# Second expert product with the weights stationary in fp32, embedding rows fetched by DMA, router weights spread by DMA, and new orders on every engine

## The chip, the cores and the metric

The kernel runs on one core of one Trainium2 chip. The metric is the device time of one execution in microseconds, taken as the median of several runs. Before the change it is 456.68 us (three runs, 455.52 to 457.79). The kernel is one program for five engines: TensorE (PE in the profile; its weight loads are PEld), VectorE (DVE), ScalarE (ACT), GpSimd (POOL) and SyncE (SP, which only issues transfers here).

## The reference

64 sequences of 128 tokens pass through five stages. D is 64, and H is the running activation [64, 128, 64].

```
h = tok(x)                    # pe = emb_table[pos_index(x)]; normalised over the sequence axis;
                              # h_n = pe @ W_in.T; rel = equal tokens, lower triangle, columns summed to 1;
                              # h = rel.T @ h_n + b
h = h + rnn(layernorm(h))     # batch of 64, hidden 64; hn = tanh(xp_t + h @ W_hh.T), scan over the leading axis
h = h + moe8(layernorm(h))    # softmax of 8 logits, the two largest kept as cw;
                              # sum over e of cw[e] * (gelu(x @ W1[e] + b1[e]) @ W2[e] + b2[e]), hidden 128
h = h + attn(layernorm(h))    # softmax(x x.T / 8) @ x for each sequence
h = h + moe32(layernorm(h))   # argmax of 32 logits; relu(relu(x @ W1 + b1) @ W2 + b2), hidden 16
```

The position index is (length - t) where the token is not 0, and row 0 of the table where it is 0.

## The kernel before

The 64 sequences are worked in NG = 16 groups of GS = 4 sequences: 512 tokens each (GT), H as 128 partitions (time) by 256 columns (4 sequences of 64). Two pipelines follow one another. `front` does tokens, RNN and the eight experts; `back` does attention and the 32 experts. Every engine has its own function `front(i)` and `back(i)`, a hand-written list of `step(work, group, ...)`: in round i a step works on group i minus some lag, so one round holds work of five or six groups. `run` writes the first rounds out, loops over the middle ones, and writes the last out; before the change it is called once for `front` and once for `back`. Each engine executes its list strictly in order, and semaphores tie the lists together.

What the change touches, in the order in which a group meets it:

- **Positions.** `pos_h` is computed on DVE, stored to DRAM and loaded back for all partitions as `pos_b`; `one_hot` (DVE, L966 and L967) makes a one-hot matrix of it, `embed` (PE, L589, L590) multiplies the table with it, `pe_squares` and `pe_out` (ACT) take the norm and the copy, `scale_w_in` (POOL) makes a scaled weight per sequence, `project` (PE, L596) and `gather` (PE, L606, L607) follow, with `hn_out` and `hn_low` (L982) splitting into two fp16 halves.
- **RNN.** `turn_x1` (PE, L615) turns four sequences one by one to 64 partitions; `rnn_input` (L634) is two matmuls of 64 rows, 64 output partitions and 256 columns in fp32; four dependent `rnn_step`s (L623) alternate with `tanh` on ACT.
- **Experts.** `up(m, e)` (L678, L679) writes 512 columns; `gelu` (ACT, L489) makes `hT`. `down(m, e)` (L691, L706) has the tokens stationary and the weights moving, 64 columns: experts with even e in fp32, 4 matmuls; experts with odd e in three fp16 products, 12 matmuls, for which ACT makes `hTh` (`hidden_high`, L495) and DVE `hTl` (`hidden_low`, L1102). The bias goes in first as a matmul of 512 columns (L691). `weigh` (DVE, L1113) multiplies a pair of experts with the router weights `CW`, and `expert_sum` (POOL, L378 and L380) adds each half to H, eight additions of 256 columns per group.
- **Between the pipelines.** `front` ends on each engine before its `back` begins. On DVE, `prepare_first_bias` and `prepare_second_bias` stand behind `back(0)` and `back(1)`.

PSUM has eight banks. `ps_up` and `ps_dn` have two each, and `down` of pair p waits for `prod_rdy` of pair p-2; `up` of expert e waits for `gelu` of expert e-2.

## Time and profile before

| | |
|---|---|
| median of 3 runs | 456.68 us |
| profiled execution, span from its first to its last instruction | 460.0 us |
| PE busy | 394.2 us (86%), 4208 matmul records |
| DVE busy | 393.2 us (85%) |
| ACT busy | 326.7 us (71%) |
| POOL busy | 307.2 us (67%) |
| mean granted TensorE clock | 0.931 of 2.4 GHz |
| data moved | 10.77 MB, 23 GB/s over the span |

The profile lists no time of its own for the profiled execution beside its span; 460.0 us is 3.3 us above the median, and there is no larger part outside it to account for. Busy means that an instruction of the engine was in execution. Matmuls overlap, so the time that one takes from the next is read from start to start, not from its duration. The granted clock is 1.00 at 2.4 GHz and 0.50 at 1.2 GHz.

### The profile page before, as it was taken

To read this page: it belongs to the slowest core of one execution; us is meant where nothing else is said; L and a number is where in the kernel's file an instruction comes from. 1 tells how busy PE (TensorE), PEld (TensorE's weight loads), DVE (VectorE), ACT (ScalarE), POOL (GpSimd) and SP (SyncE) were. 2 spreads that over 40 slices of the span, in tenths; PEclk is the share of its full clock that TensorE was granted. 3 is DMA by queue.
4 is the path that set the end of the run, shared out by engine and by line. 5 is a ranking of instruction groups with operands and counts; after the bars stand their busy time and mean duration, and the time that the engine had idled before them with its cause. 6 is when DMAs were issued, how large, how long until landed. Compare 5 with 4: busy or idle time off the path is not lost.

```text
span 460.0 us, 14562 instructions
## 1 busy us (share of the span) xinstructions
PE 394.2 (86%) x4208; PEld 292.8 (64%) x4208; DVE 393.2 (85%) x1558; ACT 326.7 (71%) x803; POOL 307.2 (67%) x530
## 2 busy tenths in 40 slices
PE   0238999999999999999999999854589999999996
PEld 0125577676677676767667767633477778777764
DVE  4386679999969999999996989986348999999995
ACT  1134689889869888988985978833447888887763
POOL 5376338766847866866784775774676788878731
PEclk9999999999869999999996999985558999999999
DMA  1733332000000000000000000000000000000011
GB/s 45 225 93 94 101 105 70 3 0 0 0 0 0 0 0 0 0 0 0 0 0 0 0 2 2 2 2 0 0 0 2 14 11 23 23 12 23 14 36 36
DMA packets 13787, 10.77 MB, mean 23 GB/s; under 512 B 9344, under 2 KB 11584, under 8 KB 13632
## 3 DMA queue, kind: packets, MB, share of 16 engines
q1 hardware_dynamic: 13760, 10.45, 8.1%
q8 instruction: 13, 0.21, 0.2%
q14 instruction: 14, 0.11, 0.1%
HBM read 8.33 MB, written 2.11 MB: 23 GB/s over the span
## 4 chain that ended last, share of the span: by engine, by line
PE 43%; DVE 29%; issue 14%; ACT 5%; POOL 3%; DMA 2%; DVEq 2%; POOLq 0%; SPq 0%; ACTq 0%
PE ps_dn L706 5%; PE ps_t L753 5%; DVE hTl L1102 4%; PE ps_x L820 4%; PE ps_t L760 4%; DVE prod L1113 3%; DVE graph L973 3%; PE ps_t L746 2%; ACT x L438 2%; PE ps_xp L623 2%; DMA W<-weights 2%; PE ps_dn L805 2%; PE ps_up L678 2%; PE ps_dn L691 2%; PE ps_up L679 1%
## 5 line engine op out<-in xcount | busy, mean ns | idle before, releaser
L489 ACT ACTIVATE hT<-ps_up,W 128x512 f32<-128x512 f32 x128 | 85.6, 680 | 6.6 <-PE ps_up L679 5.4
L378 POOL TENSOR_TENSOR H<-H,prod 128x256 f32 (+1 forms) x64 | 52.1, 814 | 45.8 <-DVE prod L1113 42.8
L706 PEld LDWEIGHTS ps_dn<-W,hT 128*128 128x128 f32 x512 | 69.1, 197 | 5.6 <-ACT hT L489 0.6
L706 PE MATMUL ps_dn<-W,hT 128*128 128x64 f32 x512 | 66.0, 273 | 0.0
L380 POOL TENSOR_TENSOR H<-H,prod 128x256 f32 (+1 forms) x64 | 51.7, 807 | 8.3 <-POOL H L378 3.3
L678 PE MATMUL ps_up<-XS,w_hi 128*128 (+1 forms) x128 | 51.5, 402 | 0.8 <-ACT hT L489 0.8
L679 PE MATMUL ps_up<-XS,w_lo 128*128 (+1 forms) x128 | 51.3, 401 | 0.0
L1113 DVE TENSOR_TENSOR prod<-ps_dn,CW 128x512 f32<-128x512 f32 x64 | 43.7, 683 | 3.2 <-PE ps_dn L706 1.8
L1102 DVE TENSOR_TENSOR hTl<-hT,hTh 128x512 f16<-128x512 f32 x64 | 45.6, 713 | 0.7 <-ACT hTh L495 0.6
L495 ACT ACTIVATE hTh<-hT 128x512 f16<-128x512 f32 x64 | 40.3, 630 | 1.5
L438 ACT ACTIVATE x<-H,nmr_att,rstd_att 128x64 f32 (+1 forms) x64 | 22.9, 429 | 18.7 <-POOL nmr_att L370 9.5
L473 ACT ACTIVATE state<-ps_xp,rnn_bias 128x64 f32<-128x64 f32 x64 | 19.8, 310 | 22.1 <-PE ps_xp L623 20.9
L691 PE MATMUL ps_dn<-b_parts,ones 96*128 96x512 bf16 x64 | 25.2, 393 | 7.7 <-DVE prod L1113 7.6
L623 PEld LDWEIGHTS ps_xp<-state,whh_bd 128*128 128x128 f32 x128 | 23.5, 219 | 12.6 <-issue 9.8
L706 PE MATMUL ps_dn<-w_hi,hTh 128*128 128x64 f16 x256 | 30.3, 196 | 0.6 <-DVE hTl L1102 0.6
L706 PEld LDWEIGHTS ps_dn<-w_hi,hTh 128*128 128x128 f16 x256 | 24.4, 100 | 9.2 <-DVE hTl L1102 1.5
L706 PE MATMUL ps_dn<-w_hi,hTl 128*128 128x64 f16 x256 | 30.2, 196 | 0.0
L706 PE MATMUL ps_dn<-w_lo,hTh 128*128 128x64 f16 x256 | 30.2, 196 | 0.0
L447 ACT ACTIVATE pe_sq<-ps_t 64x128 f32<-64x128 f32 x64 | 16.4, 263 | 18.5 <-PE ps_t L590 18.4
L438 ACT ACTIVATE x<-H,nmr_rnn,rstd_rnn 128x64 f32 (+1 forms) x64 | 23.0, 433 | 8.8 <-POOL nmr_rnn L370 8.8
L623 PE MATMUL ps_xp<-state,whh_bd 128*128 128x64 f32 x128 | 28.4, 308 | 0.4 <-ACT state L473 0.4
L706 PEld LDWEIGHTS ps_dn<-w_lo,hTh 128*128 128x128 f16 x256 | 23.7, 100 | 7.7 <-issue 1.1
(226 smaller groups left out, 1366.5 us busy)
## 6 DMA issues: line engine op xcount, KB each, us to landing
tok_b<-tok SPq DMA_DIRECT2D x16, 256.0 KB, 2.9
pos_b<-pos_scratch SPq DMA_DIRECT2D x16, 128.0 KB, 3.2
out<-H SPq DMA_DIRECT2D x16, 128.0 KB, 2.0
W<-weights SPq DMA_DIRECT2D x1, 1740.0 KB, 8.8
W<-weights SPq DMA_DIRECT2D x1, 161.0 KB, 2.3
tok_i<-tok SPq DMA_DIRECT2D x1, 32.0 KB, 2.1
tok_ci<-tok_cols SPq DMA_DIRECT2D x1, 32.0 KB, 2.0
emb_last<-emb_tail SPq DMA_DIRECT2D x1, 24.0 KB, 2.1
```

Of the source, the lines that this page charges most:

```text
L378: pool.tensor_tensor(Hg3(m), Hg3(m), prod[:, k, :, 0, :], ALU.add).then_inc(sum_a, 1)
L380: pool.tensor_tensor(Hg3(m), Hg3(m), prod[:, k, :, 1, :], ALU.add).then_inc(sum_b, 1)
L438: last = act.activation(dst[:, s, 0:D], Hg(g)[:, s * D:(s + 1) * D], ACT.Identity, bias=nmr[k][:, s:s + 1], scale=rstd[k][:, s:s + 1])
L489: act.activation(hT[:, e % 4, :], ps_up[e % 2][:, :], ACT.Gelu, bias=w("b1")[:, e:e + 1], scale=1.0 / WS).then_inc(gelu_rdy, 1)
L495: act.activation(hTh[:, e // 2 % 2, :], hT[:, e % 4, :], ACT.Copy).then_inc(high_rdy, 1)
L623: pe.matmul(ps_xp[:, k * HALF:(k + 1) * HALF], whh_bd[:, :], state[:, prev, :], start=False, stop=True, skip_group_check=True).then_inc(st ...
L678: pe.matmul(ps_up[e % 2][:, :], w1_hi[:, e * H1:(e + 1) * H1], xs, start=True, stop=False)
L679: pe.matmul(ps_up[e % 2][:, :], w1_lo[:, e * H1:(e + 1) * H1], xs, start=False, stop=True).then_inc(up_mm, 1)
L691: pe.matmul(ps_dn[p % 2][:, :], ones3[:, :], b2_parts[:, 2 * p * D:(2 * p + 2) * D].unsqueeze(1).broadcast_to([96, GS, 2 * D]), start=True ...
L706: last = pe.matmul(ps_dn[p % 2][:, c:c + D], hid[:, s * T:(s + 1) * T], wgt, start=False, stop=True, skip_group_check=True)
L1102: dve.tensor_tensor(hTl[:, e // 2 % 2, :], hT[:, e % 4, :], hTh[:, e // 2 % 2, :], ALU.subtract).then_inc(low_rdy, 1)
L1113: dve.tensor_tensor(prod[:, p % 2, :, :, :], ps_dn[p % 2][:, :].rearrange("p (s k d) -> p s k d", s=GS, k=2), cw.unsqueeze(3).broadcast_to ...
```

## The change

- **Positions** (`stage_windows`, `hand_over` on SP, `norms`, `gather`, `project` on PE). The table is reversed on the host; DVE splits it and its squares into parts, which go to DRAM once as rows of 320 half-precision values. SP reads from `start_row` where a sequence begins (four register loads per group), fetches 128 consecutive rows per sequence into `stage`, and copies them into `win` when PE has finished the group before. PE then takes squared norms with 12 matmuls of one column, gathers with the table part stationary (64 output partitions, two sequences at once), and projects two sequences per matmul with a block-diagonal `w_in`. `one_hot`, `embed`, `pe_squares`, `pe_out`, `hn_out`, `hn_low` and the scaled weights go.
- **RNN.** `turn_x1` turns two sequences at once to 128 partitions; `rnn_input` is four matmuls of 128 columns with a block-diagonal `w_ih`.
- **Experts.** `down(m, p)` is two fp32 matmuls for a pair: the weights of each expert are stationary (128 rows, 64 columns), all 512 tokens move, one expert writes partitions 0 to 63 and the other 64 to 127. `hidden_high`, `hidden_low`, the fp16 parts and the bias matmul go. The product is now transposed, so the router weights must lie along the columns: PE turns `CW` (`turn_weights`), ACT copies it (`cw_out`), SP stores it (`store_weights`) and loads it back with four transfers that repeat it over 64 partitions (`spread_weights`, `CWB`). `weigh` adds the bias and multiplies. POOL adds pairs (three additions of 512 columns per group), and PE folds the two halves and turns back with four fp32 matmuls against `fold` (`fold_pairs`); DVE adds the result to H (`add_experts`).
- **Orders.** All lists are new. `run` lets `back(0)` begin beside the last rounds of `front` on PE, DVE and POOL; on ACT it begins behind `front`. The two bias preparations of DVE stand in its first rounds, those of POOL ahead of its first round, and ACT issues two of the weight transfers. In `back` PE's `second` lags six rounds instead of five, and POOL's `finish` eight instead of seven.

The core of the diff:

```diff
-            def down(m, e):
...
-                    pe.matmul(ps_dn[p % 2][:, :], ones3[:, :],
-                              b2_parts[:, 2 * p * D:(2 * p + 2) * D].unsqueeze(1).broadcast_to([96, GS, 2 * D]),
-                              start=True, stop=False, skip_group_check=True)
...
+            def down(m, p):
...
+                if after_first(m) or p > 1:
+                    pe.wait_ge(prod_rdy, m * 4 + (p - 1))
+                pe.wait_ge(gelu_rdy, m * 8 + (2 * p + 2))
+                for h in range(2):
+                    e = 2 * p + h
+                    last = pe.matmul(ps_dn[p % 2][h * D:(h + 1) * D, :], w("w2")[:, e * D:(e + 1) * D],
+                                     hT[:, e % 4, :], start=True, stop=True, skip_group_check=True)
                 last.then_inc(dn_mm, 1)
 
+            def turn_weights(r):
...
+                pe.wait_ge(sm_steps, (r + 1) * SM_STEPS)
+                pe.transpose(ps_x[0:GS * E1, 0:T], CW[:, :], ident[:, :]).then_inc(cwT_mm, 1)
+
+            def fold_pairs(m):
...
+                pe.wait_ge(sum_rdy, m * 3 + 3)
+                for s in range(GS):
+                    last = pe.matmul(ps_x[:, s * D:(s + 1) * D], both[:, s * T:(s + 1) * T], fold[:, :],
+                                     start=True, stop=True)
+                last.then_inc(fold_mm, 1)
```

```diff
+            def hand_over(g):
...
+                hold(sp, ss_mm, g)
+                hold(sp, gath_mm, g)
+                sp.dma_start(win[:, :, :].rearrange("p s c -> p (s c)"), slot(g)).then_inc(win_ld, 16)
+                sp.dma_start(mask_g[:, :], mask_c[:, bass.ts(g, GS)]).then_inc(win_ld, 16)
+
+            def store_weights(g):
+
+                hold(sp, cwT_rdy, g + 1)
+                sp.dma_start(cw_dram[g].rearrange("h p s t -> (h p s) t"), cwT[:, :]).then_inc(cw_st, 16)
+
+            def spread_weights(g):
+
+                hold(sp, cw_st, g * 16 + 16)
+                for q in range(2):
+                    if after_first(g):
+                        hold(sp, prod_rdy, g * 4 + (2 * q - 2))
+                    for h in range(2):
+                        rows = cw_dram[g, h, 2 * q:2 * q + 2].rearrange("p s t -> (p s t)")
+                        sp.dma_start(CWB[h * D:(h + 1) * D, 2 * q:2 * q + 2, :].rearrange("d p t -> d (p t)"),
+                                     rows.partition_broadcast(D)).then_inc(cw_ld[q], 16)
...
+            def front(i):
+                step(spread_weights, i - 7)
+                step(hand_over, i - 2)
+                step(stage_windows, i - 1)
+                step(store_weights, i - 6)
+                step(load_tokens, i)
```

```diff
             def weigh(m, p):
 
...
+                hold(dve, cw_ld[p // 2], m * 32 + 32)
+                dve.wait_ge(dn_mm, m * 4 + (p + 1))
...
+                dve.scalar_tensor_tensor(out=prod[:, p, :], in0=ps_dn[p % 2][:, :], scalar=w("b2c")[:, p:p + 1],
+                                         in1=CWB[:, p, :], op0=ALU.add, op1=ALU.mult).then_inc(prod_rdy, 1)
...
-            run(pe, back, 5)
+            run(pe, front, 5, back, 6, 3)
```

How this stands in the instruction streams. First TensorE in a middle round of `front`, before the change: one pair of experts, from its bias matmul on. `W` is the fp32 weight tile, `w_hi`, `w_lo`, `hTh`, `hTl` are the fp16 parts.

```order
L691 MATMUL ps_dn<-b_parts,ones 128x512
L706 MATMUL ps_dn<-W,hT 128x64 x4
L678 MATMUL ps_up<-XS,w_hi 128x512
L679 MATMUL ps_up<-XS,w_lo 128x512
L706 MATMUL ps_dn<-w_hi,hTh 128x64
L706 MATMUL ps_dn<-w_lo,hTh 128x64
L706 MATMUL ps_dn<-w_hi,hTl 128x64
```

After the change, the second half of a round of the first written-out ones (`L708` is `rnn_input`, `L695` an `rnn_step`, `L783` the turned router weights, `L758` and `L759` the first expert product):

```order
L772 MATMUL ps_dn<-hT,W 64x512 x2
L708 MATMUL ps_xp<-x1T,W 64x2x64 x4
L695 MATMUL ps_xp<-state,whh_bd 128x64
L772 MATMUL ps_dn<-hT,W 64x512 x2
L695 MATMUL ps_xp<-state,whh_bd 128x64
L783 MATMUL ps_x<-ident,CW 32x128
L758 MATMUL ps_up<-XS,w_hi 128x512
L759 MATMUL ps_up<-XS,w_lo 128x512
```

A pair was 17 matmuls with 64 or 512 moving columns, and is two with 512; the two stand side by side, and no VectorE result stands between `gelu` and them.

Second, VectorE between the two pipelines, before the change: behind the last two products of `front` come the statistics of attention and then the bias preparation (`part`, `own`, `f_pick`).

```order
L1113 TENSOR_TENSOR prod<-ps_dn,CW 128x512 x2
L942 BN_STATS bn_att<-H 128x6 x4
L948 BN_AGGR mv_att<-bn_att 128x2 x4
L913 TENSOR_SCALAR W<-W 96x512
L914 TENSOR_TENSOR part<-W,own 96x512
L915 TENSOR_SCALAR own<-own 32x512
L916 CAST f_pick<-part 96x512
```

After the change, at the same place:

```order
L1051 BN_STATS bn_att<-H 128x6 x4
L1057 BN_AGGR mv_att<-bn_att 128x2 x4
L1220 TENSOR_TENSOR H<-ps_x,H 128x256
L1215 SCALAR_TENSOR_TENSOR prod<-ps_dn,W,CWB 128x512 x4
L1051 BN_STATS bn_att<-H 128x6 x4
L1057 BN_AGGR mv_att<-bn_att 128x2 x4
```

The first group's attention statistics now stand ahead of the last group's four products, and the bias preparation is gone from here.

Third, SyncE in its loop after the change, from the router weights of one group to the embedding rows of another (before the change the loop held two transfers, `tok_b` and `pos_b`; ISA rows compute addresses and waits):

```order
L341 DMA CWB<-cw_scratch 64x1024
L341 ISA
L341 DMA CWB<-cw_scratch 64x1024
L243 ISA x2
L325 ISA
L325 DMA win<-stage 128x1280
L326 ISA
L326 DMA mask_g<-mask_c 128x4
L243 ISA x2
L313 ISA
L313 TENSOR_LOAD start_row
```

Four such `TENSOR_LOAD`s with their transfers follow, then the store of the turned weights and `tok_b`: twelve transfers per round where there were two.

## Rows read from the trace of the kernel before

**Rows 1.** Stages: stretch, length, busy us (instructions) of PE PEld DVE ACT POOL, clock, DMA, GB/s.
```profile
0.00:32.50 32.50, 5.51 (x22) 2.96 (x23) 18.33 (x59) 6.08 (x25) 17.15 (x40) 1.00 0.42 124
32.50:72.46 39.96, 37.40 (x283) 25.71 (x284) 27.91 (x132) 26.93 (x83) 21.13 (x36) 1.00 0.35 100
72.46:271.77 199.31, 188.51 (x1959) 140.71 (x1956) 187.46 (x743) 167.74 (x436) 141.36 (x229) 0.95 0.01 2
271.77:315.45 43.68, 31.32 (x351) 23.52 (x351) 40.14 (x118) 28.53 (x57) 30.52 (x40) 0.92 0.01 2
315.45:429.36 113.91, 105.46 (x1203) 81.84 (x1204) 93.88 (x435) 80.99 (x175) 85.28 (x169) 0.85 0.04 11
429.36:460.00 30.64, 26.01 (x399) 18.08 (x397) 25.44 (x76) 16.41 (x31) 11.72 (x20) 0.97 0.13 32
```

**Rows 2.** The same view: a round with the lower clock, and one of the steady rounds.
```profile
121.53:141.27 19.74, 19.07 (x162) 13.88 (x161) 15.21 (x64) 14.22 (x38) 11.88 (x20) 0.74 0.00 0
205.43:221.45 16.02, 15.03 (x165) 11.24 (x164) 15.79 (x63) 14.04 (x38) 11.80 (x20) 1.00 0.00 0
```

**Rows 3.** PE in order of time: start us, us, instruction; the RNN input and its successor.
```profile
192.67 0.65 PE L634 MATMUL ps_xp<-x1T,W 64*64 64x256 f32 x4
...
193.25 0.43 PE L623 MATMUL ps_xp<-state,whh_bd 128*128 128x64 f32 x2
```

**Rows 4.** PE in order of time: bias and even expert; odd expert; turning and projecting.
```profile
198.31 0.39 PE L691 MATMUL ps_dn<-b_parts,ones 96*128 96x512 bf16 x1
...
198.54 1.00 PE L706 MATMUL ps_dn<-W,hT 128*128 128x64 f32 x8
...
199.38 0.39 PE L623 MATMUL ps_xp<-state,whh_bd 128*128 128x64 f32 x2
...
200.24 0.19 PE L706 MATMUL ps_dn<-w_hi,hTh 128*128 128x64 f16 x1
...
200.56 0.19 PE L706 MATMUL ps_dn<-w_hi,hTl 128*128 128x64 f16 x1
...
203.94 0.60 PE L615 MATMUL ps_x<-ident,x 128*64 128x128 f32 x4
...
204.47 1.10 PE L596 MATMUL ps_t<-w_in_n,peT 64*128 64x64 f32 x8
```

**Rows 5.** Groups of VectorE: busy us, mean ns of one, idle time before it.
```profile
L1102 DVE TENSOR_TENSOR hTl<-hT,hTh 128x512 f16<-128x512 f32 x64 | 45.6, 713 | 0.7 <-ACT hTh L495 0.6
...
L1113 DVE TENSOR_TENSOR prod<-ps_dn,CW 128x512 f32<-128x512 f32 x64 | 43.7, 683 | 3.2 <-PE ps_dn L706 1.8 <-POOL H L380 0.9
...
L982 DVE SCALAR_TENSOR_TENSOR hn_lo<-ps_t,hn_hi 128x256 f16<-128x256 f32 x16 | 6.7, 418 | 3.1 <-ACT hn_hi L460 3.1
```

**Rows 6.** VectorE's long small operation, and GpSimd in the same time.
```profile
219.91 1.25 DVE L1037 SCALAR_TENSOR_TENSOR rest<-pick,ldiff 128x32 f32<-128x32 f32 x1
...
219.82 0.61 POOL L390 TENSOR_TENSOR w_in_n<-W,pe_rn 64x256 f32<-64x256 f32 x1
...
220.40 0.72 POOL L378 TENSOR_TENSOR H<-H,prod 128x256 f32 x1
```

**Rows 7.** Groups of GpSimd: additions of 256 and of 512 columns.
```profile
L380 POOL TENSOR_TENSOR H<-H,prod 128x256 f32 x44 | 35.9, 816 | 6.7 <-POOL H L378 3.3
...
L348 POOL TENSOR_TENSOR f_lo<-W,f_hi 128x512 f16<-128x512 f32 x1 | 1.1, 1086 | 0.1
```

**Rows 8.** SyncE in order of time: one transfer being issued.
```profile
20.14 0.34 SPq L287 DMA_DIRECT2D tok_b<-tok  x1
```

**Rows 9.** DMA issues: KB each, us to landing.
```profile
tok_b<-tok SPq DMA_DIRECT2D x16, 256.0 KB, 2.9
...
W<-weights SPq DMA_DIRECT2D x1, 1740.0 KB, 8.8
```

**Rows 10.** Chain that ended last: start us, us, what; the first group's embedding.
```profile
25.81 0.87 DVE H L999 x4
```

**Rows 11.** ACT in order of time: attention's first normalisation, and the idle time before it.
```profile
313.96 1.43 ACT L438 ACTIVATE x<-H,nmr_att,rstd_att 128x64 f32<-128x64 f32 x4 [9.50 <-POOL nmr_att L370]
```

More of the change, by code:

```diff
@@ new lines, in back @@
+                step(normalise, i, "att", x3, ctx_mm, x3_rdy)
+                step(relu, i - 5, 1)
+                step(route_out, i - 4)
+                step(x3T_out, i)
+                step(high_half, i - 2)
+                step(relu, i - 5, 2)
+            mid, late = COLS["_mid"], COLS["_late"]
+            act.dma_start(W[:, mid:late], weights[:, mid:late]).then_inc(w_mid, 16)
+            act.dma_start(W[:, late:], weights[:, late:]).then_inc(w_late, 16)
+            act.wait_ge(consts, 1)
@@ new lines, in norms @@
+            def norms(t):
+                if isinstance(t, int) and t == 0:
+                    pe.wait_ge(zero_rdy, 1)
+                ended(pe, x1T_rdy, t - 1)
+                ended(pe, cwT_rdy, t - 3)
+                ended(pe, h3_rdy, t - 5)
+                windows_in(t)
+                ended(pe, ss_rdy, t)
+                for j in range(GS // 2):
+                    for c in range(3):
+                        for r in range(2):
+                            s = 2 * j + r
+                            last = pe.matmul(ps_x[r * HALF:(r + 1) * HALF, j:j + 1], win_b[:, s, (2 + c) * D:(3 + c) * D],
+                                             mask_g[:, s:s + 1], start=(c == 0), stop=(c == 2), skip_group_check=True)
+                last.then_inc(ss_mm, 1)
@@ new lines, in gather @@
+            def gather(t):
+                ended(pe, h1_rdy, t)
+                ended(pe, gathT_rdy, t)
+                windows_in(t)
+                pe.wait_ge(graph_rdy, t + 1)
+                for j in range(GS // 2):
+                    for c in range(2):
+                        for r in range(2):
+                            s = 2 * j + r
+                            last = pe.matmul(ps_t[r * HALF:(r + 1) * HALF, j * T:(j + 1) * T], win[:, s, c * D:(c + 1) * D],
+                                             graph[:, s, :], start=(c == 0), stop=(c == 1), skip_group_check=True)
+                last.then_inc(gath_mm, 1)
@@ L736, in front @@
                 step(up, i - 3, 2)
-                step(down, i - 4, 7)
-            run(pe, front, 4)
+                step(turn_x2, i - 2)
+                step(up, i - 3, 3)
+                step(rnn_step, i - 1, 3)
+                step(down, i - 3, 0)
             def turn_x3(a):
+                if isinstance(a, int) and a == 0:
+                    pe.wait_ge(h1_rdy, NG)
                 wait_pos(pe, ctx_rdy, a)
@@ L866, in _ @@
+            last.then_inc(zero_rdy, 1)
             dve.wait_ge(ids, 1)
```

698 lines of the change are left out of this document (355 added, 343 removed).

## The prediction

> **What bounds the kernel now.** I read the stages first, cut at PE's turning of x1 (first, fourth and sixteenth group), at attention's first and last turning, and at the end [rows 1]. The reader is to see six parts: 32.5 us until the first x1 is turned, 40.0 us of filling, 199.3 us for twelve rounds of the first pipeline, 43.7 us of passage, 113.9 us for fifteen rounds of the second pipeline, and 30.6 us of running out. In the twelve rounds DVE is busy 187.5 us and PE 188.5 us of 199.3, ACT and POOL far less. One steady round shows which of the two leads [rows 2]: it takes 16.02 us, of which DVE is busy 15.79 and PE 15.03, so DVE bounds it and PE is right behind. Two of the twelve rounds are longer; the one shown takes 19.74 us at a mean clock of 0.74, which is 10 us of it at 1.2 GHz. Before such a stretch PE did what it does in every round, so what let the clock fall isn't plain. The two cost 7 us, hence 199.3 = 12 x 16.02 + 7. In the passage, ACT stands idle for 9.50 us before attention's first normalisation [rows 11], because POOL and DVE must first end their front lists. The filling of the second pipeline runs at 1.2 GHz for the most part (0.85 over its stretch [rows 1]).
>
> **The steady round, PE.** Start to start [rows 4], a pair of experts cost a bias matmul 0.23 (198.31 to 198.54), an even expert 0.84 (198.54 to 199.38) and an odd one 0.35 (200.24 to 200.56 is eleven of twelve): 1.42, times four pairs 5.68 us. Also gone are turning x1 0.53, projecting 1.0 (1.10 with its tail), three embedding matmuls of 512 columns at 0.23 = 0.69, and gathering with eight small ones at 0.03 = 0.23. That leaves 15.03 - 8.16 = 6.9 us.
>
> What comes: no 512-column fp32 matmul is in the trace. The nearest row is the RNN input [rows 3]: two fp32 matmuls of 256 columns each, on 64 output partitions 0 to 63 and 64 to 127, from start to the successor's start 0.58 us. They are four records. Served one by one at the bias matmul's rate (512 columns in 0.23, twice the columns per fp32 record's time) four records of 256 would take about 0.9; 0.58 says that the two halves ran side by side. The new pair is the same form with 512 columns and all 128 rows. If 0.15 of the 0.58 is entering and leaving the tiled form, it costs 0.86 + 0.1; if all of it scales, 1.16. I take 0.95, since the entry doesn't grow with columns: 3.8 us per round. Side by side is the assumption of the sum; one by one it would be 1.8 per pair. Folding is four fp32 matmuls with 128x128 stationary, the form of an even expert: 0.84. Norms, twelve at 0.03 plus switching: 0.55. Gathering 0.45, projecting half of the old 1.10 and four tiny ones 0.65, turning x1 half of 0.53, turning the router weights a quarter: 0.4 together. The RNN input stays. Sum 6.7, so PE needs 13.6 us.
>
> The Trainium skill (TensorEngine Tiling (Array Packing), Tiling Modes) says that tiles work independently but that a change of tiling mode drains the engine. The rows agree with the first. By the second the eight tiled groups of a round would each pay twice; at 0.1 us that is 1.6 us per round, most of which my 0.95, 0.55 and 0.45 hold; if a drain cost 0.2 the round would be 15 us and the time 429.
>
> **The steady round, the others.** DVE loses four `hidden_low` at 0.60 start to start (0.71 each with its tail [rows 5]), `hn_low` 0.34 and two one-hot steps of about that kind, 0.46: 3.2 us. `weigh` keeps its price: it still reads PSUM and one SBUF operand of 512 columns, 683 ns [rows 5]. `add_experts` and `norm_sums` add 0.45. A further gain is contention: DVE's `rest`, 32 columns, took 1.25 us and ended with the second of two POOL operations (219.91 + 1.25 = 221.16, 220.40 + 0.72 = 221.12 [rows 6]), so it waited for them. By the same reading of the round's other long small steps, such waits are some 2.6 us of it (0.9 at least, this one alone). POOL's eight additions of 0.72 to 0.82 become three of about 1.3 (256 columns 816 ns, a 512-column one 1086 ns [rows 7]; bounds 1.1 and 1.6), 3.9 us for 6.5; I take 1.6 us of contention instead of 2.6. DVE: 15.8 - 3.2 + 0.45 - 1.0 = 12.0. ACT loses four `hTh`, four squares and three copies, gains three short ones: 14.0 to about 11. POOL falls to 9. PE now leads, and the round is 13.6 us. What is late next is PE itself; its waits (on `gelu`, on `tanh`) were 1.0 us of 16.0 and I expect ACT's slack to hold them in what the overlap of tails in 15.03 already counts.
>
> **SP.** Twelve transfers a round at 0.34 us each [rows 8] plus waits are 4 to 6 us, and four register loads that the trace has no row for. Each costs between nothing and a landing of 2.9 us [rows 9]; I take 1 us, since one word comes and nothing else, and the list is 9 us (5 to 17), under the round. Queued behind `hand_over`, which waits for PE's gathering in mid-round, are the fetches and the store of router weights; behind the store's landing, the spread. 1.9 MB per round moves beside the work; 1740 KB took 8.8 us [rows 9]. The Trainium skill (Runtime: NRT & Kernel Launch, Instruction fetch mechanics) puts a register load at about 200 ns; by that estimate the list is 6 us, and no row here has one.
>
> **The ends.** Start to the first turning: DVE's way to a stored table, the store, the fetch and POOL's nine preparation steps (now ahead of its first round) take the place of positions and the late weights; I find 31 us (28 to 36) for 32.5. Filling, three rounds: the old chain from embedding to turning took 6.7 us (25.81 [rows 10] to 32.50 [rows 1]); with projecting, gathering and the copy some 9.3, so 28 for 40.0. Twelve rounds at 13.6 = 163; of clock falls I keep two, dearer now that PE leads (a 10 us stretch at half rate is 5 us): 173 for 199.3. Passage: six tenths of a round, two thinner rounds of 9.5 and 9 and the last pair's chain of 8 (POOL's add, fold), 35 for 43.7; the 9.50 us of idle ACT go, since attention's statistics and the bias preparation are done earlier, where the filling hides them; without that cover they would cost their 6 us again. Second pipeline: PE's work is unchanged, 113.9; running out has one more `second` per list, 4 us: 34.6 for 30.6.
>
> Sum: 31 + 28 + 173 + 35 + 113.9 + 34.6 = 415.5 against 460.0. The median lies 3.3 us under that execution's span: **412 us**.
>
> **Rivals.**
> - *Main* (PE's round of 13 to 14.5 us): 399 to 428. Chance 0.58.
> - *DVE or a chain leads low, PE's pairs at 0.86 and no clock fall*: 12.3 us per round: 12 x 1.3 + 10 less, three thinner rounds 3 less: 384. For it: the mean clock of the twelve rounds is 0.95 [rows 1]; against it: PE's small tiled groups. 0.14.
> - *PE waits in its new order*, or contention stays at 2.6 with POOL's longer additions and DVE needs 14 or more: a round of 15 us, 12 x 1.4 + 4 more: 433. 0.17.
> - *The pair runs one by one*: 0.86 more per pair, 17.0 us per round, 12 x 3.4 + 7: 460, no change. Against it the 0.58 us [rows 3]. 0.05.
> - *The router weights' round trip decides* (the slower side). From the last softmax step of a group to its first `weigh` there is 0.8 of a round. In it lie PE's turn in order (to 1.5), the copy 0.5, the store (one issue and a landing, 0.4 + 2.9 [rows 8, 9]), two issues 0.7 and the landing of 512 KB in a busy queue, 2.9 to 8.8 [rows 9]: 9 to 15 us. `weigh` waits for it, behind `weigh` all of DVE, and behind that `down` of pair 2. Up to 10.9 us it is hidden; at 13.3 it makes a round of 16.6 and eats the whole gain; at 15 the round is 18.7 and the time 488. For it: all of it is transfers that the trace of before doesn't have. Against it: 256 KB landed in 2.9. 0.06.
>
> **How the numbers follow.** This measurement can't tell less than 0.5% from no change. The prediction is the main case's 412. 392 to 436 holds the main case, the waiting case and part of the low one, some 0.8; the pair's bounds 0.86 and 1.16 alone give 406 to 425. Faster by over 0.5%: 0.58 + 0.14 + 0.17 and part of the last two, 0.92. Slower by over 0.5%: 0.06. Within: 0.02.
>
> **What would show it.** Pair of experts, start to successor, near 0.95 us on PE (1.8 would be one by one). A steady round near 13.6 with PE busy over 95% and DVE near 12; if DVE is the fuller one, contention was mis-sized. No DVE idle time put down to the spread. First turning at 31, fourth at 59, sixteenth at 232, attention's first at 267. POOL's additions near 1.3 us. I am wrong if the round is over 15 us, if the clock falls oftener now that the load is other, or if SP's list is as long as the round.

## The result, and the profile after

The changed kernel takes 427.19 us (median of 4 runs, 426.48 to 427.45) where the kernel before takes 456.1 us beside it (454.0 to 457.79). The ratio of the two is 0.9346, interval 0.930 to 0.9391. The prediction was 412 us in a range of 392 to 436. The sign, the range and the price of a pair of experts held. The claim that PE would lead the round did not, and the point lies 15 us too low.

The page of the changed kernel, its totals, its chain and its costliest new groups:

```profile
span 424.7 us, 13375 instructions
...
PE 355.3 (84%) x3444; PEld 220.9 (52%) x3444; DVE 339.2 (80%) x1463; ACT 271.6 (64%) x628; POOL 246.8 (58%) x433
...
PEclk9999999999999999999999999975559999999999
...
PE 43%; DVE 27%; issue 11%; DMA 7%; SPq 4%; ACT 4%; DVEq 2%; POOL 2%; POOLq 0%; ACTq 0%
...
L772 PE MATMUL ps_dn<-hT,W 128*64 128x512 f32 x256 | 68.4, 616 | 0.8 <-DVE prod L1215 0.8
L444 POOL TENSOR_TENSOR both<-both,prod 128x512 f32<-128x512 f32 x32 | 40.5, 1266 | 28.8 <-DVE prod L1215 28.4
L1215 DVE SCALAR_TENSOR_TENSOR prod<-ps_dn,W,CWB 128x512 f32<-128x512 f32 x64 | 47.5, 746 | 5.4 <-DMA CWB<-cw_scratch 3.9
```

POOL's additions take 1.27 us (I had 1.3), the weighting 0.75 (I had 0.68). Over the whole span DVE waits 3.9 us for the spread router weights, none of it in the steady round shown next. Cut at the same events as [rows 1], from the first x1 turning on (columns as there), and behind the dots one steady round:

```profile
31.98:63.24 31.26, 27.40 (x233) 18.72 (x234) 19.75 (x120) 18.17 (x52) 12.35 (x27) 1.00 0.41 121
63.24:238.51 175.27, 155.90 (x1364) 85.60 (x1361) 158.51 (x683) 127.58 (x314) 99.85 (x157) 1.00 0.49 128
238.51:274.39 35.88, 32.65 (x191) 12.96 (x191) 26.69 (x93) 23.86 (x50) 17.01 (x20) 1.00 0.38 90
274.39:391.81 117.42, 106.33 (x1163) 80.68 (x1162) 89.62 (x427) 78.43 (x171) 87.90 (x171) 0.84 0.04 10
391.81:424.70 32.89, 28.58 (x453) 19.68 (x449) 26.43 (x81) 18.78 (x35) 11.89 (x21) 0.99 0.16 34
...
152.09:166.75 14.66, 12.99 (x115) 7.21 (x116) 13.33 (x59) 10.69 (x27) 8.37 (x14) 1.00 0.50 136
```

A steady round takes 14.66 us instead of 16.02 [rows 2]. PE is busy 12.99 (I had 13.6) and DVE 13.33 (I had 12.0). Neither fills the round, so the waits have to be looked for. PE in order of time, with the idle time before an instruction in brackets:

```profile
152.09 0.41 PE L686 MATMUL ps_x<-ident,x 128*128 128x128 f32 x2 [0.73 <-DVE H L1220]
...
153.92 1.08 PE L772 MATMUL ps_dn<-hT,W 128*64 128x512 f32 x4
154.83 0.61 PE L708 MATMUL ps_xp<-x1T,W 128*64 128x128 f32 x8
...
159.37 0.38 PE L732 MATMUL ps_r<-ident_h,x_parts 128*128 128x128 f16 x4 [0.93 <-DVE x_parts L1069]
```

The pair of experts costs 0.91 us from start to successor (153.92 to 154.83), where I had taken 0.95: the two run side by side. PE waits twice for DVE, 0.73 us before it turns x1 (the shared bank `ps_x` has to be read by `add_experts`) and 0.93 us before it turns x2. What DVE does ahead of that, and POOL in the same time:

```profile
152.43 0.75 DVE L1215 SCALAR_TENSOR_TENSOR prod<-ps_dn,W,CWB 128x512 f32<-128x512 f32 x1 [0.19 <-issue]
...
154.37 1.14 DVE L1201 TENSOR_TENSOR lpick<-lexp,picks 128x32 f32<-128x32 f32 x1
155.54 0.21 DVE L1205 TENSOR_TENSOR CW<-lpick,lmax 128x32 f32<-128x32 f32 x1
...
157.63 1.13 DVE L1064 CAST x_parts<-x 128x256 f16<-128x256 f32 x1
...
162.30 0.87 DVE L1131 TENSOR_TENSOR ldiff<-logit,lmax 128x32 f32<-128x32 f32 x1
...
165.22 0.38 DVE L1057 BATCH_NORM_AGGREGATE mv_moe<-bn_moe 128x2 f32<-128x6 f32 x4 [0.44 <-issue]
```

```profile
154.19 1.27 POOL L444 TENSOR_TENSOR both<-prod 128x512 f32<-128x512 f32 x1 [1.10 <-DVE prod L1215]
157.35 1.27 POOL L444 TENSOR_TENSOR both<-both,prod 128x512 f32<-128x512 f32 x1 [1.89 <-DVE prod L1215]
...
161.86 1.27 POOL L444 TENSOR_TENSOR both<-both,prod 128x512 f32<-128x512 f32 x1
```

`lpick` ends at 155.51 and POOL's first addition at 155.46; the cast ends at 158.76 and the second at 158.62; `ldiff` ends at 163.17 and the third at 163.13. Operations of the shape of `lpick` and `ldiff` take 0.19 us elsewhere, and the cast takes 0.28 where no addition runs. So three small operations last as long as POOL's additions let them, 2.5 us of the round. The Trainium skill (SBUF — State Buffer, Who interferes with whom) says that a DVE operation with two SBUF inputs contends with a GpSimd operation that reads SBUF, and that a cast in a two-port mode does too. The trace agrees with the first: `lpick` and `ldiff` grow. The cast grows as well, though no row tells which mode it runs in. The weightings read one operand from PSUM, but in this round none of them stands beside an addition, so they say nothing here; rows for such operations stand under reord_b. The other two things to see are the pauses called issue, 0.44 us where the loop turns and 0.19 us ahead of the first weighting.

The theory to be tested: **contention**, these 2.5 us, is what holds the round above PE's need, by way of the late x2 parts. Rivals: **order** (who waits for whom in the new lists), **PE** (its own list), **the round trip** of the router weights, and the **loop's overhead**.

### The profile page after: what moved, and what is told of

It reads as the page before. It is cut to its first block, busy times and chain, and to the rows that moved or that the text cites. A ratio compares the mean times of both kernels' runs of the same rounds, so it can differ in the third digit from the quotient of the medians.

```text
span 424.7 us, 13375 instructions
## 1 busy us (share of the span) xinstructions
PE 355.3 (84%) x3444; PEld 220.9 (52%) x3444; DVE 339.2 (80%) x1463; ACT 271.6 (64%) x628; POOL 246.8 (58%) x433
## 4 chain that ended last, share of the span: by engine, by line
PE 43%; DVE 27%; issue 11%; DMA 7%; SPq 4%; ACT 4%; DVEq 2%; POOL 2%; POOLq 0%; ACTq 0%
PE ps_t L838 5%; PE ps_x L914 5%; PE ps_t L845 4%; PE ps_dn L772 4%; DMA CWB<-cw_scratch 3%; DVE lpick L1201 3%; DVE x_parts L1064 3%; PE ps_up L896 2%; PE ps_t L831 2%; DVE ldiff L1131 2%; DVE prod L1215 2%; DVE x_parts L1069 2%; ACT x L498 2%; PE ps_up L897 2%; DVE bn_rnn L1051 2%
## 5 line engine op out<-in xcount | busy, mean ns | idle before, releaser
L772 PE MATMUL ps_dn<-hT,W 128*64 128x512 f32 x256 | 68.4, 616 | 0.8 <-DVE prod L1215 0.8
L444 POOL TENSOR_TENSOR both<-both,prod 128x512 f32<-128x512 f32 x32 | 40.5, 1266 | 28.8 <-DVE prod L1215 28.4
L1215 DVE SCALAR_TENSOR_TENSOR prod<-ps_dn,W,CWB 128x512 f32<-128x512 f32 x64 | 47.5, 746 | 5.4 <-DMA CWB<-cw_scratch 3.9
L758 PE MATMUL ps_up<-XS,w_hi 128*128 (+1 forms) x128 | 49.0, 383 | 1.0 <-ACT hT L536 1.0
L759 PE MATMUL ps_up<-XS,w_lo 128*128 (+1 forms) x128 | 48.8, 381 | 0.0
L695 PEld LDWEIGHTS ps_xp<-state,whh_bd 128*128 128x128 f32 x128 | 21.8, 203 | 25.1 <-ACT state L520 19.9
L695 PE MATMUL ps_xp<-state,whh_bd 128*128 128x64 f32 x128 | 28.4, 306 | 3.0 <-ACT state L520 3.0
L914 PE MATMUL ps_x<-f_hi,f1h 128*128 128x64 f16 x256 | 28.8, 193 | 0.2 <-DVE f1l L1312 0.2
L914 PE MATMUL ps_x<-f_hi,f1l 128*128 128x64 f16 x256 | 28.8, 193 | 0.0
L914 PE MATMUL ps_x<-f_lo,f1h 128*128 128x64 f16 x256 | 28.7, 193 | 0.0
L914 PEld LDWEIGHTS ps_x<-f_hi,f1h 128*128 128x128 f16 x256 | 23.4, 98 | 3.9 <-DVE f1l L1312 0.3
L498 ACT ACTIVATE x<-H,nmr_moe,rstd_moe 128x64 f32 (+1 forms) x64 | 23.0, 438 | 3.7 <-POOL nmr_moe L434 3.7
L838 PE MATMUL ps_t<-x3T 64*128 64x128 f32 x128 | 22.1, 323 | 3.7 <-ACT x3T L569 3.4
L914 PEld LDWEIGHTS ps_x<-f_lo,f1h 128*128 128x128 f16 x256 | 23.0, 98 | 3.6
```

The source lines that it names most:

```text
L444: pool.tensor_tensor(both[:, :], other, prod[:, p, :], ALU.add).then_inc(sum_rdy, 1)
L498: last = act.activation(dst[:, s, 0:D], Hg(g)[:, s * D:(s + 1) * D], ACT.Identity, bias=nmr[k][:, s:s + 1], scale=rstd[k][:, s:s + 1])
L695: pe.matmul(ps_xp[:, k * HALF:(k + 1) * HALF], whh_bd[:, :], state[:, prev, :], start=False, stop=True, skip_group_check=True).then_inc(st ...
L758: pe.matmul(ps_up[e % 2][:, :], w1_hi[:, e * H1:(e + 1) * H1], xs, start=True, stop=False)
L759: pe.matmul(ps_up[e % 2][:, :], w1_lo[:, e * H1:(e + 1) * H1], xs, start=False, stop=True).then_inc(up_mm, 1)
L772: last = pe.matmul(ps_dn[p % 2][h * D:(h + 1) * D, :], w("w2")[:, e * D:(e + 1) * D], hT[:, e % 4, :], start=True, stop=True, skip_group_c ...
```

## The experiments

All are edits of the changed kernel. "Round" is a steady one, from PE's turning of x1 to the next. Ratios are to the kernel before, timed beside each; its medians there were 456.1 to 457.5 us, so a difference of 1 or 2 us between two edits says little.

### thin_sums: two of POOL's three additions cut to one column

```diff
-                pool.tensor_tensor(both[:, :], other, prod[:, p, :], ALU.add).then_inc(sum_rdy, 1)
+                n = GT if p == 1 else 1
+                pool.tensor_tensor(both[:, 0:n], other[:, 0:n], prod[:, p, 0:n], ALU.add).then_inc(sum_rdy, 1)
```

> Leaves out the second and third of GpSimd's three additions of expert pairs but for one column each, so the experts' sum is not whole; all waits stay. Theory 'contention' (DVE is the fuller engine, and some 2.5 us of its 13.33 us per round are three small SBUF operations that lie still while POOL adds 512 columns): two of the three stalls go, DVE needs 11.7, PE with 13.0 leads, and the steady round falls from 14.66 to 13.3 to 13.7; over twelve rounds that is 12 to 16 us, so 411 to 415. Theory 'order' (the round is set by who waits for whom over the shared bank ps_x, 0.73 us, and over the x2 parts, 0.93 us): the x2 wait shrinks too, but with ps_x left the round stays at 14.2 or more, 421 or more. Theory 'PE' (PE's own list leads): no change.

412.8 us, ratio 0.9021 (0.895 to 0.9091); round 13.38 us. Its steady round, and the cast and `ldiff` on DVE:

```profile
149.50:162.88 13.38, 13.00 (x116) 7.24 (x116) 11.85 (x59) 10.26 (x28) 6.15 (x14) 1.00 0.52 145
```

```profile
155.05 0.28 DVE L1065 CAST x_parts<-x 128x256 f16<-128x256 f32 x1
...
158.86 0.19 DVE L1132 TENSOR_TENSOR ldiff<-logit,lmax 128x32 f32<-128x32 f32 x1
```

Both stalls are gone (1.13 to 0.28, 0.87 to 0.19 us), DVE needs 1.5 us less and PE leads at 13.00 of 13.38. Of PE's waits 0.31 us are left ahead of x1 and none ahead of x2 in this round; two other rounds of the twelve still have 0.37 and 0.62 there, and the twelve together take 163.7 us for 175.3. Shorter additions also let the fold begin sooner, so this run alone doesn't part contention from order; the next does.

### more_sums: a further addition behind each, for which no engine but POOL waits

```diff
                 pool.tensor_tensor(both[:, :], other, prod[:, p, :], ALU.add).then_inc(sum_rdy, 1)
+                wait_pos(pool, spare_s, m * 3 + (p - 1))
+                pool.tensor_tensor(spare[:, :], fixed[:, :], fixed[:, :], ALU.add).then_inc(spare_s, 1)
```

> Behind each of GpSimd's three additions stands a further one of the same size over a tile of zeros that nothing else touches; nothing waits for it but GpSimd. POOL goes from 8.4 us busy per round to 12.2, still under the 14.66 of the round. Contention: DVE meets up to three more stalls of about 0.8 us, 2.4 us, and the round grows to 16 to 17, the time to 443 to 455. Order or PE: only what GpSimd hands over late (its 4-column norms) counts, under 0.5 us per round, so up to 433.

462.19 us, ratio 1.0121 (1.005 to 1.0193): 3.0 us more of POOL's work per round (11.40 busy for 8.37), on an engine that had 6.3 us to spare, undo more than the whole gain. Round 17.10. That is beyond what I had expected, and the windows of 1 us within a round say why:

```profile
173.00:174.00 1.00, 0.97 (x6) 0.37 (x4) 1.00 (x6) 0.92 (x4) 0.40 (x1) 1.00 0.30 81
174.00:175.00 1.00, 0.00 (x0) 0.00 (x0) 1.00 (x1) 0.17 (x1) 1.00 (x2) 1.00 0.25 53
175.00:176.00 1.00, 0.00 (x0) 0.00 (x0) 0.97 (x2) 0.00 (x0) 0.91 (x1) 1.00 0.16 46
176.00:177.00 1.00, 0.66 (x6) 0.57 (x7) 1.00 (x8) 0.15 (x1) 0.30 (x2) 0.94 0.50 170
177.00:178.00 1.00, 1.00 (x5) 0.64 (x6) 1.00 (x3) 1.00 (x3) 0.85 (x2) 0.50 0.52 195
...
180.00:181.00 1.00, 1.00 (x18) 0.43 (x17) 0.90 (x4) 0.18 (x1) 1.00 (x2) 0.85 1.05 238
```

```profile
171.07 0.98 DVE L1211 TENSOR_TENSOR CW<-lpick,lmax 128x32 f32<-128x32 f32 x1
...
175.05 1.14 DVE L1075 TENSOR_TENSOR x_parts<-x,x_parts 128x256 f16<-128x256 f32 x1
```

Two more DVE operations now lie still (`CW` 0.98 for 0.21, the low half 1.14 for 0.42: 1.5 us), while `ldiff` loses 0.3 less than before. PE stands idle 2.37 us for the x2 parts, and then the clock is at 0.50 for 3 to 4 us (mean 0.90 in each of the twelve rounds but the last, 0.89): `down` takes 1.76 us there, from 177.55 to 179.31, instead of 0.91. So the 2.44 us are two things on PE: its waits grow from 1.7 to 2.7 us, about what the stalls add (1.5 - 0.3), and its busy time from 12.99 to 14.38, which is the lower clock.

### one_by_one: the pair no longer side by side

```diff
-                    last = pe.matmul(ps_dn[p % 2][h * D:(h + 1) * D, :], w("w2")[:, e * D:(e + 1) * D],
-                                     hT[:, e % 4, :], start=True, stop=True, skip_group_check=True)
+                    last = pe.matmul(ps_dn[p % 2][:, :], w("w2")[:, 2 * p * D:(2 * p + 2) * D],
+                                     hT[:, e % 4, :], start=(h == 0), stop=(h == 1), skip_group_check=True)
```

> The pair of experts no longer goes to two halves of the output partitions with 64 weight columns each: both matmuls take all 128 columns of the pair and add up in the same bank, so each output row holds both hidden vectors' products and not its own alone. Side by side (the prediction's assumption): the pair goes from 0.91 to about 1.75 us, PE from 13.0 to 16.4 us per round, and PE leads at 16.5 to 17, so 427 + 12 x 2.1 + 3 = about 455. If the pair had been served one by one all along, nothing changes: 427. If PE had as much slack as its waits (1.7 us), the growth is 3.4 - 1.7 per round: 447.

451.45 us, ratio 0.9887 (0.9853 to 0.9921). The pair, and the steady round:

```profile
164.66 1.88 PE L772 MATMUL ps_dn<-hT,W 128*128 128x512 f32 x4
166.47 0.66 PE L708 MATMUL ps_xp<-x1T,W 128*64 128x128 f32 x8
```

```profile
162.79:178.83 16.04, 16.01 (x120) 8.92 (x116) 12.90 (x58) 10.27 (x26) 8.34 (x14) 1.00 0.49 124
```

1.81 us instead of 0.91: the two column halves had been served fully side by side, and the pair itself shows nothing of the price that the prediction had put on entering and leaving the tiled form. With the pair one by one the change would have given 5 us and not 29. PE's 3.5 us more per round cost only 1.38, since its waits (1.66) go first; 0.46 us remain, which the rows don't place. (If the tiled form costs its neighbours something, it is in these: 0.12 us per pair at most.) The twelve rounds take 16 us more, the filling 3.6 and the passage 7.8. The time lies between the first case of the expectation (455) and the third (447): the first had counted 2.1 us per round where 1.38 came, the third had left out the filling and the passage.

### adds_first, reord_a, reord_b, bank_early, bank_early_ldiff: DVE's list

`adds_first` puts `add_experts` first in DVE's round; nothing else is changed.

> Only DVE's list changes: the addition of the experts' sum to H comes first in the round, four small steps earlier. PE's 0.73 us wait before it turns x1, which is put down to this addition through the shared bank, should go. Order: the round falls by up to 0.7, and 12 rounds give 8 us: 419. Contention (DVE leads): PE's wait only moves to another place, the round stays at 14.66, 427 plus or minus 1.

428.47 us, ratio 0.9407 (0.9326 to 0.9487), round 14.76. PE's 0.73 us wait is gone, and the other has grown from 0.93 to 1.61:

```profile
174.49 0.38 PE L732 MATMUL ps_r<-ident_h,x_parts 128*128 128x128 f16 x4 [1.61 <-DVE x_parts L1069]
```

Here a wait that is taken away comes back at the next place where PE needs DVE. The two reorderings keep all work and change what stands beside POOL's additions:

```diff
-                step(weigh, i - 5, 1)
-                step(softmax8, i - 4, 5)
                 step(degree, i - 1)
                 step(top2, i - 4, 12)
-                step(softmax8, i - 4, 6)
                 step(inverse_degree, i - 1)
+                step(weigh, i - 5, 1)
+                step(softmax8, i - 4, 5)
+                step(embedded, i - 1)
+                step(softmax8, i - 4, 6)
+                step(high_half, i - 3, x2, x2_parts, x2_rdy, xsT_mm, hi2_rdy)
                 step(softmax8, i - 4, 7)
+                step(low_half, i - 3, x2, x2_parts, hi2_rdy, x2p_rdy)
                 step(softmax8, i - 4, 8)
-                step(embedded, i - 1)
                 step(weigh, i - 5, 2)
                 step(stats_in, i - 1, "rnn", h1_rdy)
-                step(high_half, i - 3, x2, x2_parts, x2_rdy, xsT_mm, hi2_rdy)
-                step(low_half, i - 3, x2, x2_parts, hi2_rdy, x2p_rdy)
                 step(stats_out, i - 1, "rnn")
```

That is reord_b. reord_a has the first part of the embeddings' statistics ahead of `lpick`, all four one-hot steps between the third weighting and the fourth, and `add_states` ahead of `ldiff`.

> Only the order of DVE's list in the first pipeline: behind the second weighting stand operations that read PSUM or single small tiles (embedding, statistics), the x2 parts are made ahead of the third weighting, and the four one-hot steps behind it; behind the fourth stand the norms, the logits, adding the states and statistics. Contention: lpick and the x2 cast fall back from 1.14 and 1.13 to 0.2 and 0.3 us, ldiff from 0.87 to 0.2, part of that returns on the one-hot steps, and PE's 0.93 us wait for the x2 parts goes; the round falls from 14.66 to 13.6 to 14.0, the time to 413 to 420. Order as it stands is already even (what adds_first showed for one step): the round stays within 0.3 of 14.66, 423 to 430.

> As reord_a, but the embeddings' statistics stay behind the third weighting and cover GpSimd's second addition there, while lpick stands behind the x2 cast. If any SBUF operation with two operands or a cast lies still under an addition, the cast gets part of the first stall back (some 0.3 us) and the one-hot steps none: round 13.5 to 14.0, 413 to 420, within 2 us of reord_a. If only the order matters: as reord_a.

reord_a: 425.08 us, ratio 0.9332 (0.9246 to 0.9418), in the band of "order is already even", though its round is 14.19: twelve rounds take 169.6 us for 175.3, and the filling 35.0 for 31.3. reord_b: 420.47 us, ratio 0.9237 (0.9154 to 0.932), round 14.04. In reord_a the stalls of `lpick` and the cast went, and the one-hot steps took one over, 2.15 us for four (without a stall 0.85 for three and 0.34 for one):

```profile
187.21 2.15 DVE L1083 SCALAR_TENSOR_TENSOR graph<-tok_b,tok_c,later 128x128 f16<-128x128 f32 x4
...
191.26 0.42 DVE L1115 TENSOR_TENSOR H<-ps_r,H 128x256 f32 x1 [0.86 <-PE ps_r L722]
```

and adding the states too early waits 0.86 us for PE. reord_b is 4.6 us faster than reord_a, where within 2 had been expected; most of that is the filling, 31.8 us for 35.0. Its cast takes 0.70 us, `ldiff` 1.29, three one-hot steps 1.04 (0.2 of it a stall), and PE waits only at the shared bank:

```profile
191.81 0.41 PE L686 MATMUL ps_x<-ident,x 128*128 128x128 f32 x2 [0.80 <-DVE H L1220]
```

It also has the rows for an operation with one operand in PSUM: `embedded` beside POOL's first addition keeps the 0.86 us that it takes in the changed kernel, where it stands apart from the additions (155.69):

```profile
152.41 0.85 DVE L1108 SCALAR_TENSOR_TENSOR H<-ps_t,rdeg,W 128x64 f32 x4
...
152.54 1.27 POOL L444 TENSOR_TENSOR both<-prod 128x512 f32<-128x512 f32 x1 [1.83 <-DVE prod L1215]
```

So the edit that gave nothing alone was put on top of reord_b (bank_early), and then `add_states` ahead of `ldiff` as well (bank_early_ldiff).

> reord_b with the addition of the experts' sum first in DVE's round, the same edit that gave nothing alone (adds_first). In reord_b PE waits 0.80 us for that addition and nowhere else. If the two waits of PE (shared bank, x2 parts) replaced each other in adds_first, the edit now brings what it shows: round 14.03 to 13.5, time 420.5 to 413 to 416. If DVE's list alone sets the round, nothing again: 419 to 422.

> bank_early with the addition of the states ahead of ldiff, which in reord_b lay still for 1.1 us under GpSimd's third addition. Contention: ldiff falls from 1.29 to under 0.4; but the addition of the states then waits for PE (0.86 us in reord_a), so of 1.1 us some 0.3 stay: 0 to 4 us under bank_early, 410 to 416.

bank_early: 418.03 us, ratio 0.9108 (0.9043 to 0.9174), round 13.66 for 14.03; the edit now brings something in the round, though the time is 2 us over the end of the expected range. It did not end the third stall. `ldiff` is at 0.19 because it begins just ahead of POOL's addition, and the next operation with two SBUF operands, `cand`, stands still in its place:

```profile
157.94 0.19 DVE L1131 TENSOR_TENSOR ldiff<-logit,lmax 128x32 f32<-128x32 f32 x1
158.17 1.15 DVE L1135 SCALAR_TENSOR_TENSOR cand<-ldiff,rank 128x32 f32<-128x32 f32 x1
...
157.95 1.31 POOL L444 TENSOR_TENSOR both<-both,prod 128x512 f32<-128x512 f32 x1
```

bank_early_ldiff does end it (DVE is busy 11.63 us per round for 12.57), and gains nothing: 418.25 us, ratio 0.9143 (0.9088 to 0.9198), outside its range, round 13.68. The time goes into a wait of 0.95 us for the states, and PE, busy 13.44 of 13.68, is what leads. The steady round of bank_early:

```profile
148.36:162.02 13.66, 13.44 (x119) 7.32 (x116) 12.57 (x59) 10.52 (x26) 8.41 (x13) 1.00 0.58 138
```

PE leads, 13.44 of 13.66, at the round that the prediction had given the change itself (13.6). So a new order of DVE's list is enough to reach it, with 1.6 us of stalls left (the cast, the one-hot steps and `cand`). It is not the only way: unroll, below, comes nearly as far with all three stalls in place. Why PE is busy 13.44 us here, and 12.99 in the changed kernel, the rows don't say.

### const_spread: the router weights' round trip without its dependency

```diff
-                hold(sp, cw_st, g * 16 + 16)
-                        rows = cw_dram[g, h, 2 * q:2 * q + 2].rearrange("p s t -> (p s t)")
+                        rows = weights[h:h + 1, q * 2 * GT:(q + 1) * 2 * GT].rearrange("a n -> (a n)")
```

> The spread of the router weights reads fixed rows of the weights input and doesn't wait for the stored weights of its group: the experts are weighted with wrong numbers, all transfers stay in number and size. The round trip then costs nothing. Round trip hidden (main case): steady round 14.66 as before, only the filling gains up to the 3.9 us that DVE waits there for CWB: 423 to 427. Round trip a part of the bound: the round falls by 0.3 us or more, 421 or less.

425.7 us, ratio 0.935 (0.927 to 0.943), round 14.67: the round trip is hidden in the steady state, and costs 1.5 us in all at most; the ratios (0.935 and 0.9346) don't tell the two kernels apart.

### late_bias: DVE's bias tables behind the second pipeline's first rounds

```diff
-            run(dve, front, 6, back, 8, 3, (prepare_first_bias, prepare_second_bias))
+            run(dve, front, 6, back, 8, 3, (), (prepare_first_bias, prepare_second_bias))
```

> DVE prepares the second pipeline's bias tables behind its rounds 0 and 1 of that pipeline, as before the change, instead of behind the first pipeline's rounds 0 and 1. The prediction said that the filling hides these 6 us now and that they would cost their 6 us again without that cover: 433. If the passage has slack on DVE (its front list has thinned out there): less than 2 us, 425 to 429. If the filling wasn't covering them: the filling falls by some us and gives the loss back, about 427.

426.62 us, ratio 0.9359 (0.9279 to 0.9438): no change. The first x1 turns 2.1 us earlier (29.84), the filling is 2.6 us longer and the twelve rounds 2.1 shorter, and the passage is 2.0 us longer (37.9). So the preparation cost about 2 us where it stood, ahead of the first turning, and costs 2.0 in the passage, not 6: the move is neutral.

### unroll and bank_early_unroll: rounds written out

```diff
-            with eng.Fori(ftop + 1, calm) as i:
+            for i in range(ftop + 1, calm):
                 front(i)
...
-                with eng.Fori(own, NG) as j:
+                for j in range(own, NG):
                     back(j)
```

> The same instructions in the same order, but the rounds of both pipelines are written out and not looped: no branch at a round's end, no registers for the group, no empty instruction behind a wait. In a steady round DVE shows 0.44 us of issue at the loop's end and 0.19 ahead of the first weighting. Theory: these are a part of DVE's list that the prediction left out; the round falls by 0.3 to 0.6 us, over 12 rounds 4 to 7 us: 420 to 424. Rival: longer code comes slower, or other engines' waits fill the gap: 426 to 430.

418.57 us, ratio 0.9118 (0.9068 to 0.9168), round 13.77 to 13.79: more than expected. DVE's pauses of 0.44 and 0.19 us are gone, and with them PE's wait at the shared bank; the wait for the x2 parts is 0.78. The three stalls are all still there (1.13, 1.13 and 0.82 us). The Trainium skill (Runtime: NRT & Kernel Launch, Instruction fetch mechanics) says that a taken branch whose target lies outside the window can force a fetch and that unrolling is preferred for it. The gain agrees with the advice, but the pages of the profile speak against a fetch at every turn of the loop as its reason: the queues of kind "instruction" have 30 packets in the changed kernel, fewer than the loops of its five engines have turns (nine on DVE in the first pipeline alone), and 58 in the unrolled one, which executes 11275 instructions for 13375. What the pauses are made of stays open.

> bank_early with the rounds of both pipelines written out, as in unroll. In bank_early PE is busy 13.44 of 13.66 us, so PE leads. If the looped rounds' overhead only mattered because it stood in DVE's list (0.44 + 0.19 us), nearly nothing is left to gain: round 13.4 to 13.6, 414 to 417. If every engine's list pays it, PE's too, the gain of unroll (0.88 us per round, 8.6 us in all) comes again in full: 409 to 411.

411.14 us (6 runs, 409.13 to 412.63), ratio 0.9005 (0.8967 to 0.9043): 16 us under the changed kernel. Its steady round:

```profile
104.29:117.46 13.17, 13.04 (x119) 7.08 (x116) 12.61 (x58) 10.41 (x26) 8.33 (x14) 1.00 0.69 162
```

PE is busy 13.04 of 13.17 us and waits nowhere in it. The gain over bank_early is 7 us by the medians, at the edge of the second case; PE's own busy time loses 0.4 us of the round as well. Not all of the twelve rounds are like this one: they take 159.2 us, 13.26 each, and in four of them DVE waits 0.5 to 0.9 us for the router weights, which makes the round up to 13.71:

```profile
171.94 0.75 DVE L1215 SCALAR_TENSOR_TENSOR prod<-ps_dn,W,CWB 128x512 f32<-128x512 f32 x1 [0.88 <-DMA CWB<-cw_scratch]
```

So the round trip that was hidden at 14.66 us begins to show at 13.2.

## Why the prediction was right, and what made it 15 us too low

**By stages** (the sum's 415.5 against 424.7 measured). First turning 31, measured 32.0. Filling 28, measured 31.3: its rounds take 8.8, 10.8 and 11.7 us, where the sum had three of about 9.3, and no run says why. Twelve rounds 173, measured 175.3. Passage 35, measured 35.9. Second pipeline 113.9, measured 117.4. Running out 34.6, measured 32.9. That is 9.2 us.

The other 6 are the step "the median lies 3.3 us under that execution's span". It set a span against a time. In every run on record the time is 1.7 to 2.1 us longer than the span of the same execution, so the span of 460.0 belongs to a time of about 462, 5 us above the median; and there was such a part outside the span to account for. The changed kernel's median lies 2.5 us above its profiled span, 1.8 of it this part. Why the profiled execution was a long one can be read from the other runs of the kernel before: they take 452.1 to 453.4 us where the mean granted clock is 0.956, 457.1 to 458.5 where it is 0.942, and 460.6 to 461.9 where it is 0.931 to 0.934. (Two of 465 us at 0.944 are something else.) The profiled one had 0.931, with two falls of the clock in the twelve rounds. The changed kernel's own four differ by 1 us. A sum made against one execution carries that execution's deviation with it. It also means that some of the 29 us is the old kernel's falls: against its executions at 0.956 the gain is 25 to 26 us.

**PE's steady round.** Right in its main terms: the pair 0.91 for 0.95, side by side shown by one_by_one, PE's need 12.99 to 13.4 for 13.6, and 13.17 is what a round costs once nothing else holds it. (The terms taken off add up to 8.13, not 8.16, which changes nothing.)

**DVE's steady round: the term that was mis-sized.** "I take 1.6 us of contention instead of 2.6": it stayed at 2.5, in three stalls (`lpick` 0.95, the cast 0.85, `ldiff` 0.68). I had counted how long POOL adds, where what counts is which DVE operation stands beside an addition; a stall is as long as what is left of it. In its place the runs show 1.5 us less of DVE's time when two additions shrink, 1.5 more when two more operations are hit. DVE came out at 13.33 for 12.0: these stalls are 0.9 of the difference, the weighting's 0.06 us each a quarter of a microsecond, and the last 0.2 aren't placed.

**"PE now leads ... what is late next is PE itself"** is the step that failed. PE waited 1.66 us of each round for DVE, whose list filled 13.33 us with work and 0.63 with the loop's pauses, and waited 0.48 for PE in turn. This was the rival "PE waits in its new order, or contention stays at 2.6", a round of 15 us; the chip lay at 14.66 between it and the main case. The experiments say what in DVE's list it was: shrinking two additions gives 14 us, a new order against them 7 (reord_b) and 9 (bank_early), and taking the loops away 9 with the stalls untouched.

**The loop's overhead** stood in no term. Unrolled, it is worth 0.9 us per round, as much as the mis-sized contention. That it is the change's fault is not shown: the kernel before has loops too and was not unrolled.

**Clock.** I kept two falls at 10 us; there was none in the first pipeline (1.00 in the three stages shown). The round's error, 12 times 1.06 us = 12.7, and these 10 cancel almost wholly, and the stage of twelve rounds looked better than its parts were. So the twelve rounds came out near 173 by two errors of opposite sign, which is luck, and the total with them. Idle times of 0.93 and 1.61 us of PE let the clock stand at 1.00, and those of 1.99 to 2.54 us in more_sums were followed by a fall in each of the twelve rounds. But one of 2.09 us in bank_early (before 95.06) was followed by none. In the kernel before, where the clock was at 0.90 from 123 to 124 us and 0.50 from 124 on, PE had been idle just before for 0.67 us only:

```profile
122.88 0.39 PE L691 MATMUL ps_dn<-b_parts,ones 96*128 96x512 bf16 x1 [0.67 <-DVE prod L1113]
```

The other fall came behind such a wait too (0.66 us, at 238.84), but six more rounds have the same wait of 0.66 or 0.67 us and no fall, which bears out the prediction's "PE did what it does in every round". So idle time alone doesn't tell when the clock falls, and why the old kernel's did stays open.

**SP.** The list was 9 us in the prediction; the rows of its twelve issues add up to 8.4:

```profile
154.16 4.00 SPq L314 DMA_DIRECT2D stage<-emb_scratch  x4
158.48 0.36 SPq L331 DMA_DIRECT2D cw_scratch<-cwT  x1
159.17 0.34 SPq L300 DMA_DIRECT2D tok_b<-tok  x1
160.28 2.61 SPq L341 DMA_DIRECT2D CWB<-cw_scratch  x4
166.25 0.52 SPq L325 DMA_DIRECT2D win<-stage  x1
166.92 0.52 SPq L326 DMA_DIRECT2D mask_g<-mask_c  x1
```

The 4.00 us hold four issues of 0.35 and what lies between them: in the next round they begin at 168.83, 170.06, 171.27 and 172.48, so that 0.86 us pass from the end of one to the next. That is a register load with its address and its waits; the trace has no row for the load alone. The prediction's 1 us was near. From the first issue to the last the list takes 11.3 us (151.60 to 162.89), within the prediction's 5 to 17 and under the round; its other estimate, 6 us, was too low. The router weights' trip was rightly given little weight: const_spread left the round at 14.67. The prices of that rival don't follow from its own rounds, though: 12 times 3.0 us on the main case is 448 and not the whole gain, and 12 times 5.1 is 473, not 488.

**The ends.** The passage was right in size (35.9 for 35), but not for the reason given: the moved preparation was to save up to 6 us of it, and late_bias puts that at 2.0 of the 7.8. The second pipeline is 3.5 us longer though its work is the same; 1.1 of that lies before its sixth turning, and from there on it takes 7.6 us per round (315.80 to 391.81, ten rounds) where the kernel before took 7.36 (355.74 to 429.36). In unroll PE's turnings of x3 there lie 7.41 apart instead of 7.5, but the kernel before has them 7.3 to 7.4 apart with its loops; the cause isn't settled.

## What to carry to other kernels

When two engines contend, size the loss by what stands beside the long operation in the lists, not by how much of it there is; in these traces operations that read PSUM, statistics and reductions can stand there, and two-operand operations on SBUF and this cast should not. Moving one such operation away can put the next one in its place, as `cand` in bank_early. A wait may be worth nothing until the next one is removed with it: `add_experts` first gave nothing alone and 0.37 us per round once the x2 parts came early. And what carries this change is the pair of narrow outputs side by side on PE: without it 24 of its 29 us are gone. What the embedding rows by DMA, the wider RNN input and the overlap of the pipelines give each, no run takes apart.

## What the runs showed of the hardware

- Two fp32 matmuls with 64 stationary columns each, on two halves of the output partitions, 512 columns moving: 0.91 us together; with 128 columns each, 1.81.
- A GpSimd addition of 512 fp32 columns takes 1.27 us and holds DVE operations of 0.2 us with two SBUF operands for up to 1.3 us. Beside it, in these runs, statistics (0.60 for 0.59), reductions (0.19) and operations with one operand in PSUM (`embedded` 0.85, `logit` 0.19) keep their time.
- Granted clock: 0.50 for 3 to 4 us after PE had been idle for 1.99 to 2.54 us, in each of the twelve rounds of more_sums; 1.00 throughout behind one idle time of 2.09 us in bank_early.
- The loops cost DVE 0.44 us at a round's end and 0.19 us inside it, and this kernel 8.6 us in all.
